# The order of the operations on four engines changes in the steps of attention and in the last two pairs

## The chip, the core and the metric

The kernel runs on one core of a Trainium2 chip, as one program in one launch. A core has a matrix engine (TensorE, PE in the profile, its weight loads as PEld), a vector engine (VectorE, DVE), an activation engine (ScalarE, ACT), a general engine (GpSimd, POOL) and a queue that issues transfers (SyncE, SP). Each runs its own instructions in the order in which they are written and meets the others only through semaphores. The metric is the device time of one launch, in microseconds (us).

## The reference

32 images of 3x64x64 become 16 tokens each, by a patch embedding (five shifted copies, layer norm, a product of 3840 by 192). 128 text tokens are appended, which makes 32 sequences of 144 tokens of 192 numbers. Then come two residual layers:

```
h = concat([embed(x), txt], axis=1)                    # 32 x 144 x 192
h = h + attention(layernorm(h))                        # 12 heads of 64, causal over 144
h = h + moe(layernorm(h))                              # 8 experts, 2 of them per token, capacity 864

attention: Q, K, V = W x;  softmax((Q K^T + mask) / 8) V;  W_O
moe:       softmax(x Wr) -> top 2 -> place in the expert by a running count over all tokens,
           tokens past the capacity fall out;  gelu(x w1 + b1) w2 + b2, weighted sum
```

## The kernel before

Matrix products are made with fp16 halves: a number is split into a high and a low fp16 part, and a product is the sum of two or three products of parts. So nearly every value passes through ACT (which rounds the high part, functions `high`, `cast`, `high_a`, `high_r`) and DVE or POOL (which subtract it and keep the rest, `low`, `low_p`, `low_a`, `low_r`).

The program has three stages: the embedding, up to about 92 us; attention, from 93.6 to 607.5 us; and the experts, from there to the end.

Attention works on 18 pairs: the first two hold the image tokens, the other 16 two text sequences each. It is a software pipeline. A step `s` runs at the same time the projections of pair `s` (`item(0, n)`, ten of them), the scores, softmax and value products of pair `s-1` (`scores(1, d)`, `transpose_p(1, u)`, `pv(1, u)`, with u from 0 to 7), the output projection of pair `s-2` (`transpose_a(2, j, z)`, `merge(2, j)`), the router of pair `s-3` (`transpose_r`, `router`, `count`) and the scatter of pair `s-4` (`send`). The first argument of a function is how many pairs it lies behind.

Within a step each engine's order is a list that is written out by hand, one list for each of `step_pe`, `step_dve`, `step_act` and `step_pool`. There are two lists for each: one for the steps 1 to 16 (and what exists of it in the steps -1 and 0), and one for step 17, called `TAIL`, which finishes the last two pairs together. Nothing else sets the order: no scheduler moves an instruction.

What an operation waits for stands in its function as `wait(engine, name, value)`. The ones that matter here:

- `item(0, n)` writes one of two PSUM banks in turn. `item(0, 0)` waits for `evac_x` on ACT (L1484), which copies the transposed input out of the bank that `transpose_x` (L704) wrote; later items wait for `low(0, n-2)` on DVE (L960, L964), which follows `high(0, n-2)` on ACT (L1413, L1417).
- `transpose_a(2, j, 1)` on PE (L792) reuses the PSUM bank of `transpose_a(2, j, 0)` and waits for its copy `evac_a` on ACT (L1492). `transpose_a(2, 1, 0)` waits for `logits` on DVE (L1070). `merge(2, j)` (L803) waits for `evac_a(2, 1)` on DVE (L1015).
- `rowmax` on DVE (L922) waits for a pair of `scores` (L725, L732); `exps` on ACT (L1430) waits for `rowmax`; `cast` (L1448) and `cast_i` (L1440) on ACT, `low_p` (L1606) and `low_i` (L1599) on POOL, `transpose_p` (L744, L745, L748), `evac` on DVE (L932) and `pv` (L767 to L774) follow in a chain.
- `send` on POOL (L1655) issues an indirect transfer of 128 rows each and waits for `send_to` on DVE (L1250), the end of a chain of small DVE operations (`pick`, `slot`, `fill`, `address`, ...).
- Small DVE operations that the prediction names: `norm_h` (L1059, two instructions), `one_hot` (L1120), `next_ids` (L1233), `start_at` (L1147), `fill` (L1215, L1216, L1219).

Of the kernel before, what the change touches and what calls it, by code (L numbers as in the profile page):

```python
# [75 lines left out]
def build(nc, x, txt, gam, bet, wemb, bemb, wq, wk, wv, wo, wr, w1, b1, w2, b2, out):  # L76
# [4 lines left out]
    with ExitStack() as ctx:  # L81
# [590 lines left out]
        def step_pe(pe, s, par):  # L672
# [185 lines left out]
            if s < TAIL:  # L858
# [40 lines left out]
            else:
                scores(1, 0); transpose_a(2, 0, 0); transpose_p(2, 6); pv(2, 5); item(0, 0); transpose_p(2, 7); transpose_a(2, 0, 1); pv(2, 6)  # L900
                scores(1, 1); pv(2, 7); transpose_r(3); transpose_p(1, 0); item(0, 1); transpose_p(1, 1); pv(1, 0); scores(1, 2)
                router(3); item(0, 2); transpose_p(1, 2); transpose_a(2, 1, 0); pv(1, 1); transpose_p(1, 3); item(0, 3); scores(1, 3)
                transpose_a(2, 1, 1); pv(1, 2); pv(1, 3); merge(2, 0); merge(2, 1); transpose_p(1, 4); item(0, 4); transpose_p(1, 5)
                scores(0, 0); item(0, 5); count(3); pv(1, 4); transpose_p(1, 6); transpose_a(1, 0, 0); item(0, 6); pv(1, 5)
                transpose_p(1, 7); scores(0, 1); transpose_a(1, 0, 1); pv(1, 6); pv(1, 7); item(0, 7); transpose_r(2); transpose_p(0, 0)
                transpose_p(0, 1); item(0, 8); router(2); pv(0, 0); scores(0, 2); transpose_a(1, 1, 0); pv(0, 1); item(0, 9)
# [5 lines left out]
        def step_dve(v, ch, s, par):  # L912
# [376 lines left out]
            if s < TAIL:  # L1289
                low(1, 9)  # L1290
                norm_h(3)
                both(4)
# [32 lines left out]
                low(0, 3)
                evac(1, 0)
                rowmax(1, 4)
                low(0, 4)
                rowmax(1, 5)
# [8 lines left out]
                low(0, 6)
                one_hot(3)
                marks(3)  # L1340
                total(3)
                inv(1, 0)
                inv_total(3)
                place_img(5, 5)
# [18 lines left out]
            else:  # L1363
                norm_h(3); both(4); low(1, 9); rowmax(1, 0); rowmax(1, 1); inv(2, 2); evac(2, 6); norm(2, 2)
                pick(4); inv_both(4); evac(2, 7); evac_a(2, 0); fill(4); slot(4); start_at(3); rowmax(1, 2)
                rowmax(1, 3); inv(2, 3); evac(1, 0); norm(2, 3); low(0, 0); evac(1, 1); address(4); next_ids(4)
                send_to(4); place_img(4, 0); rowmax(1, 4); logits(3); rowmax(1, 5); top(3); place_img(4, 1); low(0, 1)
                evac(1, 2); inv(1, 0); evac(1, 3); norm(1, 0); top_at(3); shift(3); chosen(3); place_img(4, 2)
                one_hot(3); place_img(4, 3); rowmax(1, 6); evac_a(2, 1); rowmax(1, 7); low(0, 2); low(0, 3); inv(1, 1)
                total(3); norm(1, 1); inv_total(3); place_img(4, 4); shares(3); place_img(4, 5); both(3); inv_both(3)  # L1370
                residual(2); evac(1, 4); stats2(2); fill(3); aggr2(2); low(0, 4); rowmax(0, 0); rowmax(0, 1)
                counted(3); var_h(2); evac(1, 5); evac(1, 6); norm_h(2); low(0, 5); inv(1, 2); evac(1, 7)
# [673 lines left out]
```

## Time and profile before

| | us |
|---|---|
| median of three runs (lowest, highest) | 829.93 (829.52, 830.57) |
| the profiled execution, its own time | 829.61 |
| its span, first to last instruction | 827.5 |
| TensorE busy in the span | 730.3 |
| VectorE busy in the span | 646.9 |
| attention, steps 4 to 16 | 180.4 to 529.7 |
| attention, step 17 (last two pairs) | 529.7 to 607.5 |

The profiled execution's time lies 0.32 us under the median of the runs and 2.1 us over its span. A step is counted here from the start of its first `scores` matmul to that of the next step. Matmuls overlap: in a run without waits a matmul starts before the modelled end of the one ahead, so waits on PE are read from the distance of starts, compared with the distance of the same two operations where nothing is waited for.

### The profile page before, as it was taken

The page shows a single profiled execution, that of the slowest core. Times are in us where ns is not written, and L with a number is a line of the kernel's source. Part 1 is how long each engine was busy: PE and PEld are TensorE (multiplying, and loading weights), DVE is VectorE, ACT ScalarE, POOL GpSimd, SP SyncE. Part 2 cuts the span into 40 slices and gives each one's busy share as a digit, 9 for nine tenths or more (in the row PEclk, how much of TensorE's full clock was granted, in tenths as well). Part 3 has the DMA queues.
Part 4 walks back from the last instruction along what each step waited for, and adds up shares of the span by engine and source line. Part 5 has one row for each costly group of instructions (what it writes and reads, how often), then busy time and mean ns, then how long its engine had stood idle before and what let it go on. Part 6 is the DMA issues. An engine that isn't in the chain of part 4 may idle for free.

```text
span 827.5 us, 25417 instructions
## 1 busy us (share of the span) xinstructions
PE 730.3 (88%) x9539; PEld 606.4 (73%) x9539; DVE 646.9 (78%) x1848; ACT 591.1 (71%) x1383; POOL 511.0 (62%) x612
## 2 busy tenths in 40 slices
PE   3599489999999999999999999988507999999995
PEld 3599357888788888888888888876404777777774
DVE  6884378899999999999999999999653666666651
ACT  1866268888788888788888888876245767777761
POOL 7846425566577877677776777766660444445455
PEclk9799799999999999999999999999857999999998
DMA  8944113111012212121211214410005666665333
GB/s 281 232 131 90 47 59 105 36 38 39 14 45 51 57 27 53 49 54 39 57 49 48 49 43 101 122 41 16 26 3 162 136 144 147 144 146 94 34 31 35
DMA packets 97035, 63.60 MB, mean 77 GB/s; under 512 B 48047, under 2 KB 91548, under 8 KB 96657
## 3 DMA queue, kind: packets, MB, share of 16 engines
q1 hardware_dynamic: 85648, 51.24, 24.1%
q0 software_dynamic: 11264, 10.74, 8.2%
q8 instruction: 76, 1.25, 0.7%
q14 instruction: 47, 0.38, 0.2%
HBM read 39.60 MB, written 24.15 MB: 77 GB/s over the span
## 4 chain that ended last, share of the span: by engine, by line
PE 59%; DVE 13%; ACT 8%; issue 6%; POOL 2%; DMA 1%; POOLq 0%; ACTq 0%; DVEq 0%; SPq 0%
PE pj L686 9%; PE po L803 7%; PE pj L692 6%; PE pj L1829 5%; PE po L1847 4%; PE sps L725 4%; PE ptp L1847 4%; PE ops L1829 3%; DVE xn L1059 3%; PE po L792 2%; PE ptp L744 2%; PE ops L767 2%; PE ptp L745 2%; DVE nm L922 2%; PE sps L732 2%
## 5 line engine op out<-in xcount | busy, mean ns | idle before, releaser
L1936 POOL DMA_INDIRECT out<-y,tok x56 | 90.7, 1620 | 112.7 <-DVE y L1904 80.6
L1606 POOL TENSOR_TENSOR pl<-p,ph 128x384 f16<-128x384 f32 x144 | 131.8, 918 | 39.1 <-ACT ph L1448 37.3
L1430 ACT ACTIVATE p<-sps,nm 128x144 f32<-128x144 f32 (+1 forms) x432 | 129.3, 390 | 18.6 <-DVE nm L922 17.4
L1915 DVE TENSOR_TENSOR h<-g,h 128x432 f16<-128x432 f32 x96 | 58.4, 608 | 69.4 <-ACT h L1866 69.0
L686 PE MATMUL pj<-xt,wqkvh 128*128 128x256 f16 x648 | 107.3, 275 | 3.6 <-ACT xt L1484 1.6
L1655 POOL DMA_INDIRECT xg_d<-rows,sli x64 | 66.3, 1035 | 44.8 <-DVE sli L1250 34.6
L932 DVE COPY pt<-ptp 128x896 f16<-128x896 f16 (+1 forms) x144 | 85.8, 606 | 2.8 <-PE ptp L748 1.4
L960 DVE SCALAR_TENSOR_TENSOR qk<-pj,qk 128x512 f16<-128x512 f32 x108 | 73.4, 680 | 15.9 <-ACT qk L1413 15.1
L922 DVE TENSOR_REDUCE nm<-sps 128x3 f32<-128x432 f32 (+1 forms) x144 | 81.8, 589 | 2.4 <-PE sps L732 2.3
L686 PE MATMUL pj<-xt,wqkvl 128*128 128x256 f16 x432 | 83.1, 274 | 0.0
L1448 ACT ACTIVATE ph<-p 128x384 f16<-128x384 f32 x144 | 74.4, 537 | 11.1 <-PE ptp L748 9.3
L1615 POOL TENSOR_TENSOR a<-a 128x384 f16<-128x384 f32 x72 | 65.7, 913 | 18.5 <-ACT a L1458 17.6
L1413 ACT ACTIVATE qk<-pj 128x512 f16<-128x512 f32 x108 | 66.8, 619 | 13.5 <-PE pj L686 13.5
L686 PEld LDWEIGHTS pj<-xt,wqkvh 128*128 128x128 f16 x648 | 58.5, 98 | 16.7 <-ACT xt L1484 7.0
L803 PE MATMUL po<-woh,at 128*128 128x192 f16 x432 | 61.7, 252 | 5.4 <-DVE at L1015 5.4
L1861 ACT ACTIVATE g<-pj,b1t 128x432 f32<-128x432 f32 x64 | 39.3, 614 | 35.5 <-PE pj L1829 34.6
L744 PE MATMUL ptp<-ident,ph 128*128 128x128 f16 x432 | 62.8, 219 | 0.2
L745 PE MATMUL ptp<-ident,pl 128*128 128x128 f16 x432 | 62.7, 219 | 0.0
L1866 ACT ACTIVATE h<-g 128x432 f16<-128x432 f32 x96 | 54.0, 563 | 3.4
L803 PE MATMUL po<-wol,at 128*128 128x192 f16 x216 | 54.4, 252 | 0.0
L773 PE MATMUL ops<-v,pt 128*128 128x65 f16 x432 | 54.0, 192 | 0.1
L774 PE MATMUL ops<-v,pt 128*128 128x65 f16 x432 | 54.0, 193 | 0.0
(251 smaller groups left out, 2394.0 us busy)
## 6 DMA issues: line engine op xcount, KB each, us to landing
stage<-in_L_ffn_w SPq DMA_DIRECT2D x16, 384.0 KB, 6.5
xg_d<-zbuf SPq DMA_DIRECT2D x8, 588.0 KB, 6.2
xg<-xg_d SPq DMA_DIRECT2D x8, 588.0 KB, 4.3
stage<-in_L_ffn_w SPq DMA_DIRECT2D x8, 576.0 KB, 6.1
out<-h SPq DMA_DIRECT2D x36, 96.0 KB
vi<-vimg_d SPq DMA_DIRECT2D x192, 16.2 KB
hin<-in_txt SPq DMA_DIRECT2D x16, 192.0 KB, 2.9
hres<-in_txt SPq DMA_DIRECT2D x16, 192.0 KB, 3.0
```

The costliest lines, as they stand in the source:

```text
L686: mm = pe.matmul(bank[:, t * 256:(t + 1) * 256], (wqkvh, wqkvl)[w][:, b, c:c + P], xt[:, q, e, :], start=i == 0, stop=i == 4)
L744: pe.transpose(bank[:, r * P:(r + 1) * P], ph[:, u % 2, r, :], ident[:, :])
L745: mm = pe.transpose(bank[:, (3 + r) * P:(4 + r) * P], pl[:, u % 2, r, :], ident[:, :])
L803: mm = pe.matmul(po[:, j * D:(j + 1) * D], at[:, j, z, c, :], w[:, c, :], start=n == 0, stop=n == 17)
L922: v.tensor_reduce(nm[:, u % 2, :], sps[u % 2][:, 0:3 * SEQ].rearrange("p (r c) -> p r c", r=3)[:, :, lo:SEQ], X, ALU.max, negate=True).the ...
L932: v.tensor_copy(pt[:, u % 2, 0:n, :], ptp[u % 2][:, 0:n * P].rearrange("p (n c) -> p n c", n=n)).then_inc(S["ptv"], 1)
L960: v.scalar_tensor_tensor(qk[:, q, 1, n, :, :, IT:SEQ], bank[:, :].rearrange("p (t j c) -> p t j c", t=2, j=2), 1.0 / WS, qk[:, q, 0, n, :, ...
L1413: a.activation(qk[:, q, 0, n, :, :, IT:SEQ], bank[:, :].rearrange("p (t j c) -> p t j c", t=2, j=2), ACT.Copy, scale=1.0 / WS).then_inc(S[ ...
L1430: i = a.activation(p32[:, u % 2, r, lo:SEQ], sps[u % 2][:, r * SEQ + lo:(r + 1) * SEQ], ACT.Exp, bias=nm[:, u % 2, r:r + 1])
L1448: a.activation(ph[:, u % 2, :, :], p32[:, u % 2, :, IT:SEQ], ACT.Copy).then_inc(S["phd"], 1)
L1606: g.tensor_tensor(pl[:, u % 2, :, :], p32[:, u % 2, :, IT:SEQ], ph[:, u % 2, :, :], ALU.subtract).then_inc(S["pll"], 1)
L1936: g.indirect_dma_start(out, bass.IndirectOffsetOnAxis(ap=tok[0:n, 1 - par, u, :], axis=0), y2[0:n, 1 - par, u, :], None, compute_op=ALU.ad ...
```

## The change

The same operations are issued with the same operands; only the eight lists are written in another order. For the steps up to 16 the lists of PE, DVE, ACT and POOL change at a few places; for step 17 they are rewritten over their first four fifths. The embedding, the SP list, the waits inside the functions and the experts are as before. The step lists of the diff, and one line of a step-17 list as an example:

```diff
 step_pe, s < TAIL
                 transpose_p(2, 7)
+                item(0, 2)
                 transpose_a(2, 0, 1)
-                item(0, 2)
...
                 transpose_p(1, 0)
+                transpose_p(1, 1)
                 transpose_a(2, 1, 0)
                 scores(1, 2)
-                transpose_p(1, 1)
...
+                pv(1, 0)
                 merge(2, 0)
-                pv(1, 0)
...
+                transpose_x(-1)
                 count(3)
-                transpose_x(-1)
 step_dve, s < TAIL
                 both(4)
+                pick(4)
+                rowmax(1, 0)
+                rowmax(1, 1)
                 inv_both(4)
                 place_img(5, 0)
-                rowmax(1, 0)
-                rowmax(1, 1)
-                pick(4)
+                slot(4)
+                address(4)
                 start_at(3)
-                slot(4)
+                low(0, 0)
                 fill(4)
-                address(4)
-                low(0, 0)
...
                 inv(1, 1)
+                low(0, 8)
                 norm(1, 1)
-                low(0, 8)
 step_act, s < TAIL
                 high_r(3)
+                high(0, 0)
                 exps(1, 0)
-                high(0, 0)
                 evac_a(2, 0)
...
                 cast(1, 6)
+                cast_i(1, 6)
                 high_a(1, 1)
-                cast_i(1, 6)
+                high(0, 9)
                 cast_i(1, 7)
+                evac_x(-1)
                 cast(1, 7)
-                high(0, 9)
-                evac_x(-1)
 step_pool, s == TAIL (one line of nine)
-                low_p(1, 4); low_p(1, 5); low_i(1, 4); low_i(1, 5); send(4, 1, 0); send(4, 1, 1); low_a(1, 0); low_p(1, 6)
+                send(4, 1, 0); send(4, 1, 1); low_p(1, 4); low_i(1, 4); low_p(1, 5); low_i(1, 5); low_a(1, 0); low_p(1, 6)
```

First place, PE at the start of a step (here of step 9). `L748` ends a `transpose_p`, `L792` is `transpose_a(2, 0, 1)`, the four rows of `L686` are `item(0, 2)`, `L725` begins `scores(1, 1)`. Before:

```order
L748 MATMUL ptp<-ident,pi 128x128
L792 MATMUL po<-ident,a 128x128 x6
L686 MATMUL pj<-xt,wqkvh 128x256 x3
L686 MATMUL pj<-xt,wqkvl 128x256 x2
L686 MATMUL pj<-xt,wqkvh 128x256 x3
L686 MATMUL pj<-xt,wqkvl 128x256 x2
L725 MATMUL sps<-qk 128x144 x18
```

Now:

```order
L748 MATMUL ptp<-ident,pi 128x128
L686 MATMUL pj<-xt,wqkvh 128x256 x3
L686 MATMUL pj<-xt,wqkvl 128x256 x2
L686 MATMUL pj<-xt,wqkvh 128x256 x3
L686 MATMUL pj<-xt,wqkvl 128x256 x2
L792 MATMUL po<-ident,a 128x128 x6
L725 MATMUL sps<-qk 128x144 x18
```

The ten matmuls of `item(0, 2)` moved ahead of the six transposes of `transpose_a(2, 0, 1)`.

Second place, ACT at the turn from step 8 to step 9. `L1417` is `high(0, 9)`, `L1484` is `evac_x`, `L1501` is `high_r` and opens the step, `L1430` is `exps`, `L1413` is `high(0, n)`, `L1492` is `evac_a(2, 0)`. Before:

```order
L1458 ACTIVATE a<-a 128x384
L1440 ACTIVATE pi<-p 128x48 x2
L1448 ACTIVATE ph<-p 128x384
L1417 ACTIVATE v<-pj 128x6x64
L1484 ACTIVATE xt<-pj 128x2x3x128
L1501 ACTIVATE rows<-xn 128x2x192
L1430 ACTIVATE p<-sps,nm 128x144 x3
L1413 ACTIVATE qk<-pj 128x4x128
L1492 ACTIVATE at<-po 128x768
```

Now:

```order
L1440 ACTIVATE pi<-p 128x48
L1458 ACTIVATE a<-a 128x384
L1417 ACTIVATE v<-pj 128x6x64
L1440 ACTIVATE pi<-p 128x48
L1484 ACTIVATE xt<-pj 128x2x3x128
L1448 ACTIVATE ph<-p 128x384
L1501 ACTIVATE rows<-xn 128x2x192
L1413 ACTIVATE qk<-pj 128x4x128
L1430 ACTIVATE p<-sps,nm 128x144 x3
L1492 ACTIVATE at<-po 128x768
```

`high(0, 9)` and `evac_x` moved ahead of the last `cast` (L1448), and `high(0, 0)` ahead of the first `exps`.

Third place, POOL in step 17 around the four `send` of pair 13. `L1606` is `low_p`, `L1599` is `low_i`, `L1615` is `low_a`, `L1655` is `send`. Before:

```order
L1606 TENSOR_TENSOR pl<-p,ph 128x384 x2
L1599 TENSOR_TENSOR pi<-p,pi 128x48
L1615 TENSOR_TENSOR a<-a 128x384
L1655 DMA xg_d<-rows,sli 6912x196 x2
L1606 TENSOR_TENSOR pl<-p,ph 128x384 x2
L1599 TENSOR_TENSOR pi<-p,pi 128x48 x2
L1655 DMA xg_d<-rows,sli 6912x196 x2
L1615 TENSOR_TENSOR a<-a 128x384
```

Now:

```order
L1655 DMA xg_d<-rows,sli 6912x196 x2
L1606 TENSOR_TENSOR pl<-p,ph 128x384
L1599 TENSOR_TENSOR pi<-p,pi 128x48
L1606 TENSOR_TENSOR pl<-p,ph 128x384
L1599 TENSOR_TENSOR pi<-p,pi 128x48
L1615 TENSOR_TENSOR a<-a 128x384
L1655 DMA xg_d<-rows,sli 6912x196 x2
L1606 TENSOR_TENSOR pl<-p,ph 128x384
L1599 TENSOR_TENSOR pi<-p,pi 128x48
L1606 TENSOR_TENSOR pl<-p,ph 128x384
L1599 TENSOR_TENSOR pi<-p,pi 128x48
L1615 TENSOR_TENSOR a<-a 128x384
```

The sends moved ahead of the big subtractions, and no two `low_p` stand next to each other any more: a small `low_i` lies between them.

## Rows read from the trace of the kernel before

**Rows 1.** Windows of five steps: length; busy PE, PEld, DVE, ACT, POOL; clock; DMA.

```profile
206.90:234.78 27.88, 26.42 (x406) 22.52 (x403) 25.52 (x79) 22.60 (x64) 15.86 (x25) 1.00 0.14 32
...
287.59:314.01 26.42, 26.28 (x405) 22.52 (x403) 24.86 (x79) 22.65 (x64) 19.98 (x29) 1.00 0.20 50
...
340.41:368.61 28.20, 26.50 (x404) 22.51 (x402) 26.94 (x91) 22.72 (x64) 20.05 (x29) 1.00 0.18 44
...
395.02:422.07 27.05, 26.27 (x404) 22.50 (x402) 25.35 (x79) 22.56 (x64) 20.30 (x30) 1.00 0.22 57
...
529.69:607.54 77.85, 56.94 (x866) 48.26 (x863) 63.64 (x213) 43.69 (x121) 53.07 (x71) 0.90 0.17 44
```

**Rows 2.** Timeline of PE, steps 8 and 9: start, length, instructions, idle time before.

```profile
300.17 0.41 PE L732 MATMUL sps<-maskt,identd 64*128 64x384 bf16 x4
300.51 0.23 PE L744 MATMUL ptp<-ident,ph 128*128 128x128 f16 x1
...
314.58 0.41 PE L732 MATMUL sps<-maskt,identd 64*128 64x384 bf16 x4
315.01 0.50 PE L686 MATMUL pj<-xt,wqkvh 128*128 128x256 f16 x3
...
318.65 0.22 PE L745 MATMUL ptp<-ident,pl 128*128 128x128 f16 x1
318.71 0.22 PE L748 MATMUL ptp<-ident,pi 128*128 128x128 f16 x1
319.04 0.51 PE L792 MATMUL po<-ident,a 128*128 128x128 f16 x6
```

**Rows 3.** Timeline of ACT at the start of step 9.

```profile
314.15 0.80 ACT L1484 ACTIVATE xt<-pj 128x768 f16<-128x768 f16 x1
...
316.87 0.93 ACT L1430 ACTIVATE p<-sps,nm 128x144 f32<-128x144 f32 x3 [0.26 <-DVE nm L922]
317.68 0.61 ACT L1413 ACTIVATE qk<-pj 128x512 f16<-128x512 f32 x1
318.15 0.83 ACT L1492 ACTIVATE at<-po 128x768 f16<-128x768 f16 x1
```

**Rows 4.** Waits of PE in steps 4 to 16: total us, times, longest.

```profile
PE po L792 <- ACT at L1492: 3.6, 5, 1.0
PE po L792 <- DVE lg L1070: 1.9, 2, 0.9
```

**Rows 5.** Waits of PE in the whole span: two of the first steps.

```profile
PE pj L686 <- ACT xt L1484: 1.6, 2, 0.9
...
PE pj L704 <- DVE v L964: 1.2, 3, 0.8
```

**Rows 6.** Timeline of DVE in step 17: two long small instructions, one idle time.

```profile
544.71 2.49 DVE L1120 TENSOR_TENSOR oh<-iota,ix 128x32 f16<-128x32 f32 x1
...
565.26 3.33 DVE L1233 TENSOR_SCALAR tid<-tid 128x2 f32<-128x2 f32 x1
...
575.68 1.12 DVE L922 TENSOR_REDUCE nm<-sps 128x3 f32<-128x432 f32 x2 [0.67 <-PE sps L732]
```

**Rows 7.** Timeline of POOL beside those two instructions.

```profile
545.32 1.81 POOL L1606 TENSOR_TENSOR pl<-p,ph 128x384 f16<-128x384 f32 x2
...
564.82 1.04 POOL L1655 DMA_INDIRECT xg_d<-rows,sli  x1 [2.29 <-DVE sli L1250]
...
567.63 0.92 POOL L1606 TENSOR_TENSOR pl<-p,ph 128x384 f16<-128x384 f32 x1
```

**Rows 8.** Timeline of PE in step 17: two merges' starts, and what follows the second.

```profile
548.44 0.26 PE L803 MATMUL po<-woh,at 128*128 128x192 f16 x1 [2.05 <-DVE at L1015]
...
571.80 0.34 PE L803 MATMUL po<-woh,at 128*128 128x192 f16 x1 [2.74 <-DVE at L1015]
...
574.65 0.73 PE L725 MATMUL sps<-qk 64*128 64x144 f16 x18
```

**Rows 9.** Window of the second merge in step 17, columns as in rows 1.

```profile
571.80:575.57 3.77, 3.77 (x41) 3.23 (x41) 3.03 (x12) 1.75 (x7) 1.78 (x3) 0.65 0.06 17
```

More of the change, by code:

```diff
@@ L903, in step_pe @@
[L903 to L906, printed above, removed]
@@ L1322, in step_dve @@
                 top(3)
+                evac(1, 0)
+                low(0, 3)
+                low(0, 4)
+                rowmax(1, 4)
+                rowmax(1, 5)
                 top_at(3)
                 place_img(5, 3)
[L1325 to L1329, printed above, removed]
                 evac_a(2, 1)
@@ L1336, in step_dve @@
                 shift(3)
+                low(0, 6)
+                inv(1, 0)
                 chosen(3)
[L1338 to L1344, printed above, removed]
                 evac(1, 2)
@@ L1363, in step_dve @@
             else:
[L1364 to L1372, printed above, removed]
-                norm(1, 2); pick(3); start_at(2); rowmax(0, 2); evac_a(1, 0); rowmax(0, 3); inv(1, 3); slot(3)
@@ L1374, in step_dve @@
-                norm(1, 3); low(0, 6); address(3); evac(0, 0); send_to(3); evac(0, 1); logits(2); low(0, 7)
-                top(2); next_ids(3); top_at(2); shift(2); chosen(2); rowmax(0, 4); rowmax(0, 5); inv(0, 0)
-                one_hot(2); norm(0, 0); low(0, 8); evac_a(1, 1); low(0, 9); evac(0, 2); total(2); place_img(4, 6)
-                inv_total(2); shares(2); both(2); inv_both(2); fill(2); next_ids(2); rowmax(0, 6); rowmax(0, 7)
-                residual(1); stats2(1); evac(0, 3); aggr2(1); evac(0, 4); var_h(1); inv(0, 1); counted(2)
@@ L1379, in step_dve @@
-                norm(0, 1); evac(0, 5); pick(2); start_at(1); norm_h(1); slot(2); address(2); evac(0, 6)
-                inv(0, 2); send_to(2); norm(0, 2); evac_a(0, 0); evac(0, 7); inv(0, 3); norm(0, 3); logits(1)
+                norm_h(3); low(1, 9); rowmax(1, 0); rowmax(1, 1); inv(2, 2); evac(2, 6); norm(2, 2); both(4)
+                pick(4); inv_both(4); evac(2, 7); slot(4); fill(4); address(4); start_at(3); send_to(4)
+                next_ids(4); place_img(4, 0); place_img(4, 1); rowmax(1, 2); rowmax(1, 3); evac_a(2, 0); inv(2, 3); evac(1, 0)
@@ new lines, in step_dve @@
+                norm(2, 3); evac(1, 1); low(0, 0); rowmax(1, 4); logits(3); rowmax(1, 5); top(3); place_img(4, 2)
+                top_at(3); low(0, 1); evac(1, 2); inv(1, 0); evac(1, 3); norm(1, 0); chosen(3); shift(3)
+                one_hot(3); evac_a(2, 1); place_img(4, 3); place_img(4, 4); rowmax(1, 6); rowmax(1, 7); low(0, 2); low(0, 3)
+                place_img(4, 5); total(3); inv_total(3); place_img(4, 6); residual(2); shares(3); stats2(2); both(3)
+                aggr2(2); inv_both(3); var_h(2); fill(3); low(0, 4); rowmax(0, 0); inv(1, 1); evac(1, 4)
@@ new lines, in step_dve @@
+                norm(1, 1); rowmax(0, 1); counted(3); evac(1, 5); norm_h(2); low(0, 5); evac(1, 6); inv(1, 2)
+                evac(1, 7); norm(1, 2); evac_a(1, 0); rowmax(0, 2); rowmax(0, 3); inv(1, 3); pick(3); norm(1, 3)
+                slot(3); low(0, 6); address(3); evac(0, 0); send_to(3); evac(0, 1); logits(2); start_at(2)
+                top(2); next_ids(3); top_at(2); shift(2); chosen(2); one_hot(2); rowmax(0, 4); rowmax(0, 5)
+                inv(0, 0); low(0, 7); norm(0, 0); evac_a(1, 1); evac(0, 2); low(0, 8); low(0, 9); total(2)
@@ L1381, in step_dve @@
+                rowmax(0, 6); rowmax(0, 7); inv_total(2); shares(2); residual(1); evac(0, 3); stats2(1); evac(0, 4)
+                inv(0, 1); aggr2(1); norm(0, 1); var_h(1); counted(2); evac(0, 5); both(2); pick(2)
+                norm_h(1); evac(0, 6); inv(0, 2); inv_both(2); norm(0, 2); slot(2); evac_a(0, 0); evac(0, 7)
+                fill(2); address(2); start_at(1); send_to(2); inv(0, 3); next_ids(2); norm(0, 3); logits(1)
                 top(1); top_at(1); shift(1); chosen(1); one_hot(1); total(1); inv_total(1); shares(1)
@@ L1528, in step_act @@
                 cast(1, 1)
+                high(0, 2)
                 cast_i(1, 0)
-                high(0, 2)
                 cast_i(1, 1)
```

65 lines of the change are left out of this document (37 added, 28 removed).

## The prediction

> **What bounds the kernel now.** I read the windows by step first. The reader is to see that the steady step of attention is TensorE's: in step 8 PE is busy 26.28 of 26.42 us, DVE 24.86, ACT 22.65, POOL 19.98 [rows 1]. So an order can win only what PE waits, and it may lose when DVE, the next engine, is made late by more than the 1.56 us that it has over. Second, some steps are longer though their PE work is the same: step 5 by 27.88 - 26.42 = 1.46 us, step 10 by 1.78, step 12 by 0.63; step 14 is another like 10, step 16 another like 12. Third, step 17 is of another kind: 77.85 us, PE busy 56.94 (and at a granted clock of 0.90 in the mean), DVE 63.64. There the last two pairs have too little work beside them, and chains from engine to engine set the time.
>
> The timeline of PE then shows the waits inside a regular step, by the distance of starts [rows 2]. From the last matmuls of `scores` to the next operation it is 0.34 us where a transpose follows (300.17 to 300.51) and 0.43 where `item(0, 0)` follows (314.58 to 315.01): 0.09 of waiting. Transposes follow each other in 0.06 (318.65 to 318.71), but from the last one to `transpose_a(2, 0, 1)` it is 0.33: 0.27 of waiting. ACT's timeline says for what: `evac_x` ends at 314.15 + 0.80 = 314.95 and the item starts 0.06 later; `evac_a(2, 0)` ends at 318.15 + 0.83 = 318.98 and the transpose starts 0.06 later [rows 3]. The list of PE's waits over steps 4 to 16 holds almost only this same place: five longer waits for ACT's copy, 3.6 us, and two for `logits`, 1.9 us [rows 4].
>
> **The change part by part.** No instruction is added or removed, none gets another shape, and no transfer moves on SP; the cost of every edit is a wait that goes or comes. All sums are against the profiled execution, 829.61 us (span 827.5), which lies 0.32 under the median of the runs.
>
> *Regular steps.* `item(0, 2)`, ten matmuls, now stands between the transposes and `transpose_a(2, 0, 1)`. It takes over a microsecond, four times the wait of 0.27. It needs `low(0, 0)` on DVE instead. Before, `high(0, 0)` ended at 317.68 + 0.61 = 318.29; now it stands ahead of `exps(1, 0)`, where ACT sat idle for 0.26 us until `rowmax` was done [rows 3], so it ends by about 317.4 and `low(0, 0)` by about 318.2 to 318.6, against 318.77 (318.71 + 0.06) when PE would want the item. `exps(1, 0)` then starts about 0.1 later, and `evac_a(2, 0)` some 0.3 earlier. The 0.09 ahead of `item(0, 0)` goes too: `evac_x` is moved ahead of a `cast`, and `transpose_x` ahead of `count`. `low(0, 8)`, for which `transpose_x` waits, is moved ahead of `norm(1, 1)` on DVE. The other exchanges on PE (`transpose_p(1, 1)` ahead of `transpose_a(2, 1, 0)`, `pv(1, 0)` ahead of `merge(2, 0)`) put 0.4 us of ready work before two places that hardly wait now; I count 0.04 for them. Sum 0.27 + 0.09 + 0.04 = 0.40 us a step, over steps 4 to 16: 13 x 0.40 = 5.2 us. From both sides: 0 if each wait comes back elsewhere in the step, and 5.2 + 13 x 0.1 if a few more hundredths go. I take 5.2, since the covers are several times the waits and DVE keeps more than a microsecond. If the cover fails (`low(0, 0)` late), the step loses what the item waits, at most the 0.27 that it had before.
>
> *Longer steps.* In 5, 10, 12, 14 and 16 the step is 1.46 + 2 x 1.78 + 2 x 0.63 = 6.3 us longer than regular [rows 1]. In 10 and 14 `place_img` on DVE came ahead of `rowmax(1, 0)` and so held `exps` and `evac_a(2, 0)`: the longer waits for ACT, of up to 1.0 us [rows 4]. It now comes after `rowmax`, and the item covers the rest: 0.6 each. The waits for `logits` in the same two steps, 1.9 together, are behind `place_img` work that stays; `transpose_p(1, 1)` covers some 0.2 net of what PE arrives earlier. In 12 and 16 `norm_h` is long; the item covers it in part, but waits itself for `low(0, 0)`: 0.25 each. In 5 half of the excess, 0.7, is the same place, the other half is `item(0, 1)` behind a long `counted`, which stays. Sum: 1.2 + 0.2 + 0.5 + 0.7 = 2.6, bounds 0.5 and 5.
>
> *First steps.* While the pipeline fills, PE waits for `evac_x` (1.6 us in two waits) and for `low(0, 8)` ahead of `transpose_x` (1.2 in three) [rows 5]. One of the two long ones lies before any other pair exists and stays (0.9); the rest, 0.7 + 1.2, is what moving `evac_x` and `low(0, 8)` each ahead of one operation shortens. I take 1.5 for steps 1 to 3, most of it and step 3's wait of the kind of the 0.27; bounds 0.5 and 2.5.
>
> *Step 17.* Two DVE instructions of 32 and 2 columns, `one_hot(3)` and `next_ids(3)`, take 2.49 and 3.33 us [rows 6]. Each ends within 0.1 us of the end of a run of big POOL operations: the two `low_p` end at 545.32 + 1.81 = 547.13 and `one_hot` at 547.20; the run of a `send`, `low_p`, `low_a`, `low_p` lasts from 564.82 to 567.63 + 0.92 = 568.55, and `next_ids` ends at 568.59 [rows 6, 7]. So a small DVE instruction that comes while POOL runs big ones back to back is held to the end of the run. Behind each stood `evac_a(_, 1)` on DVE, for which a `merge` on PE waited 2.05 and 2.74 us [rows 8]; after the second the clock was granted at 0.65, between the levels of 1.2 and 2.4 GHz, for 3.77 us [rows 9], which cost a further 3.77 x 0.35 = 1.3.
> In the new POOL list no `low_p` follows a `low_p`, and the sends of pair 13 lie ahead. `one_hot(3)` is then held for one big operation (0.92) rather than to the end of two: gain 1.2, bounds 0 and 2.3. Ahead of the release `next_ids(3)` has a send, a `low_a` and a `low_p`, one operation less: gain 0.9, bounds 0 and 3.2. With that the second merge may keep the clock, as the first did after 2.05 us: half of 1.3, 0.7. Against it, the late part of pair 15's small work (`inv_both(2)`, `fill(2)`, `next_ids(2)`) leaves the gap in which DVE waited for PE anyway (0.67 us idle were left there, [rows 6]) and goes into the last stretch, where DVE is late: a loss of 0.8, up to 2 if `fill` is held. Sum 1.2 + 0.9 + 0.7 - 0.8 = 2.0 gained, bounds -4 (a hold as long as 3.33 lands in a new place, plus 0.8) and +6. The chain behind the last value product (merge, residual, norm, router, sends) keeps its order.
> The Trainium skill, in "SBUF — State Buffer", section "Who interferes with whom", says that VectorE and GpSimd share one pair of ports, and that whoever issues first has it for the whole instruction while the other fully blocks. The trace agrees that one blocks, but holds of 2.49 and 3.33 us go over several POOL instructions of 0.9 to 1.04, which the rule does not say. By the rule alone a hold would end with the first of them and splitting the runs would gain nothing.
>
> *Sum.* 5.2 + 2.6 + 1.5 + 2.0 = 11.3, so 829.6 - 11.3 = 818.3 us.
>
> **The rivals.** (1) *Step 17 gives it back.* The steps win their 9.3, but small instructions are held at other places: the list of step 17 has some fifteen of them in new positions. For it: POOL is busy 53.07 of 77.85 us there. Against: the runs are shorter. One hold of 3.33 and the 0.8: 829.6 - 9.3 + 4.1 = 824.4.
> (2) *The waits move.* PE's waits reappear at the next exchange with DVE, which has 1.56 us over in a step and is spread unevenly. Then half of the regular gain and 1 each of the longer and first steps stay, step 17 even: 829.6 - 2.6 - 2 = 825.0.
> (3) *Holds last for one POOL instruction only*, and the two long ones had another cause: splitting the runs gains nothing, the 0.8 stays as a loss: 829.6 - 9.3 + 0.8 = 821.1. The ends of the two rows speak against it. This is the skill's rule named above.
> (4) *Slower: DVE is held in every step.* `one_hot(3)`, `chosen(3)`, `start_at(3)` and `fill(4)` stand elsewhere in the step and meet other POOL work. Step 12 shows the price: DVE is busy 25.35 against 24.86, and the step is 0.63 longer [rows 1]. It decides from a hold of about half a microsecond more per step ahead of an `evac` or `low`. 13 x 0.63 = 8.2, and nothing won elsewhere: 837.8. Against: most of them moved behind `rowmax` or `stats2`, where DVE waits for PE.
>
> **How the numbers follow.** Forecast 0.58, (1) 0.15, (2) 0.13, (3) 0.07, (4) 0.07. The forecast's own range is 814 to 822 (step 17 within 4 us). With (1) to (3) the range is 812 to 826. A change under 0.2% (1.7 us) can't be told from none here. All but (4) and the weak end of (1) and (2) are faster by more than that: 0.90; the same 0.04; slower 0.06.
>
> **What would show it.** Right: regular steps of about 26.0 us with PE's starts at `transpose_a(2, 0, 1)` 0.06 after the matmul ahead and `item(0, 0)` 0.34 after `scores`; steps 10 and 14 under 27.5; no DVE instruction of two columns over 2 us in step 17, its length about 75.8, the second merge under 2 us. Wrong: steps that stay at 26.4 with a new wait for DVE's `low` or `evac`; or a step 17 of over 78.

## The result, and the profile after

The changed kernel takes 819.82 us in the median of four runs (819.10 to 820.19); the kernel before took 830.25 beside it. The ratio is 0.9862, 95% interval 0.984 to 0.9885: 10.4 us faster by the medians. The prediction was 818.3, range 812 to 826. The profiled execution took 819.58, its span is 817.7, 9.8 less than before.

Windows of the changed kernel by step (5, 8, 10, 12, 17), columns as in [rows 1]:

```profile
204.38:231.11 26.73, 26.31 (x405) 22.60 (x403) 25.56 (x80) 22.30 (x64) 15.83 (x25) 1.00 0.15 33
283.02:308.98 25.96, 25.96 (x404) 22.59 (x401) 25.02 (x79) 22.42 (x64) 19.85 (x29) 1.00 0.21 51
334.95:361.97 27.02, 26.25 (x406) 22.59 (x403) 26.63 (x91) 22.64 (x64) 19.81 (x29) 1.00 0.19 48
387.93:414.47 26.54, 26.13 (x405) 22.59 (x403) 25.75 (x79) 22.39 (x64) 20.82 (x30) 1.00 0.21 53
519.49:597.68 78.19, 56.44 (x866) 47.58 (x863) 63.41 (x212) 43.48 (x121) 52.71 (x71) 0.90 0.16 44
```

Every step from 1 to 16 is shorter: the regular one by 0.45 us, step 5 by 1.15, step 10 by 1.18, step 12 by 0.52. Step 17 is not: 78.19 after 77.85.

PE at the start of step 8 of the changed kernel, to be held against [rows 2]:

```profile
283.60 0.41 PE L732 MATMUL sps<-maskt,identd 64*128 64x384 bf16 x4
283.94 0.50 PE L686 MATMUL pj<-xt,wqkvh 128*128 128x256 f16 x3
...
287.64 0.22 PE L748 MATMUL ptp<-ident,pi 128*128 128x128 f16 x1
287.69 0.49 PE L686 MATMUL pj<-xt,wqkvh 128*128 128x256 f16 x3
...
288.57 0.38 PE L686 MATMUL pj<-xt,wqkvl 128*128 128x256 f16 x2
288.79 0.50 PE L792 MATMUL po<-ident,a 128*128 128x128 f16 x6
```

`item(0, 0)` follows `scores` in 0.34 us (0.43 before), the next operation follows the transposes in 0.05 (0.33 before), and `transpose_a(2, 0, 1)` follows the item without a wait. What is left in the step are four gaps of about 0.1 us, one ahead of each `scores`; they stand at the same length in the kernel before, whatever operation lies in front, so the new order has not touched them. ACT beside it, against [rows 3]:

```profile
285.24 0.60 ACT L1413 ACTIVATE qk<-pj 128x512 f16<-128x512 f32 x1 [0.62 <-PE pj L686]
285.74 0.92 ACT L1430 ACTIVATE p<-sps,nm 128x144 f32<-128x144 f32 x3
286.53 0.83 ACT L1492 ACTIVATE at<-po 128x768 f16<-128x768 f16 x1
```

`high(0, 0)` now comes first, and `exps` no longer waits for `rowmax`. The copy `evac_a(2, 0)` ends at 287.36, before the transposes of PE do (287.69): 1.43 us before its own transpose starts. The list of PE's waits over steps 4 to 16 has lost the 3.6 us for ACT of [rows 4], and the waits for `logits` went from 1.9 to 1.1. The first of these two rows is new: in steps 5, 12 and 16 `item(0, 2)` itself waits for `low(0, 0)`, 0.3 to 0.4 us each:

```profile
PE pj L686 <- DVE qk L960: 1.1, 3, 0.4
PE po L792 <- DVE lg L1070: 1.1, 2, 0.7
```

In step 17 `one_hot(3)` takes 0.19 us instead of 2.49 and `next_ids(3)` 0.15 instead of 3.33 [rows 6]. But two other small instructions of DVE are held as long, `place_img(4, 3)` (L1277) and `shift(2)` (L1096):

```profile
535.08 0.19 DVE L1120 TENSOR_TENSOR oh<-iota,ix 128x32 f16<-128x32 f32 x1
535.30 0.56 DVE L1015 COPY at<-po 128x768 f16<-128x768 f16 x1
535.78 3.17 DVE L1277 TENSOR_TENSOR ohpa<-ohimg,posa 128x16 f32<-128x16 f32 x1
...
555.94 0.15 DVE L1233 TENSOR_SCALAR tid<-tid 128x2 f32<-128x2 f32 x1
...
556.42 3.35 DVE L1096 TENSOR_TENSOR dl<-mx 128x16 f32<-128x16 f32 x1
```

POOL beside the first of them:

```profile
535.78 0.93 POOL L1606 TENSOR_TENSOR pl<-p,ph 128x384 f16<-128x384 f32 x1
536.65 0.29 POOL L1599 TENSOR_TENSOR pi<-p,pi 128x48 f16<-128x48 f32 x1
536.88 0.92 POOL L1606 TENSOR_TENSOR pl<-p,ph 128x384 f16<-128x384 f32 x1
537.75 0.28 POOL L1599 TENSOR_TENSOR pi<-p,pi 128x48 f16<-128x48 f32 x1
537.99 0.91 POOL L1615 TENSOR_TENSOR a<-a 128x384 f16<-128x384 f32 x1
```

The hold lasts from 535.78 to 538.95, POOL's run from 535.78 to 538.90: five instructions. Neither of the two small `low_i` between the big ones lets DVE in. It is not always so. In a run of the same five instructions 12 us earlier, a small instruction of DVE was held for one `low_p` alone and the next ones went through beside the `low_i`. DVE, then POOL:

```profile
524.69 0.89 DVE L1241 TENSOR_SCALAR ov<-pk 128x4 f32<-128x4 f32 x1
525.49 0.16 DVE L1147 TENSOR_TENSOR base<-ipre,tb 128x16 f32<-128x16 f32 x1
```

```profile
524.64 0.91 POOL L1606 TENSOR_TENSOR pl<-p,ph 128x384 f16<-128x384 f32 x1
525.51 0.28 POOL L1599 TENSOR_TENSOR pi<-p,pi 128x48 f16<-128x48 f32 x1
525.76 0.91 POOL L1615 TENSOR_TENSOR a<-a 128x384 f16<-128x384 f32 x1
```

The long holds of step 17 differ from this one in where they began. `one_hot(3)` and `next_ids(3)` in the kernel before and `shift(2)` now began inside a `send`, 0.36, 0.44 and 0.65 us behind its start, and `place_img(4, 3)` as a `send` ended. In steps 4 to 17 of these two traces, 71 small instructions of DVE (of the norm, the router and the placement) began inside a big subtraction of POOL and were held; 64 of these holds ended with that one subtraction. No run here tests whether the `send` is what makes a hold long.

The amount of holding did not change. Each instruction of DVE in step 17 was set against the median duration of its line and shape in the trace before; what is above it sums to 12.3 us before and 12.6 after.

Behind the second hold stood `low(0, 7)`, for which PE's `item(0, 9)` waited, then a merge at a lowered clock; the rows of [rows 8] have these in their place:

```profile
561.70 1.14 PE L692 MATMUL pj<-wqkvh,xt 128*128 128x384 f16 x3 [2.44 <-DVE v L964]
...
563.27 0.37 PE L803 MATMUL po<-woh,at 128*128 128x192 f16 x1
```

Two windows follow, against [rows 9]: `merge(1, 0)` with the `scores(0, 3)` behind it, at a granted clock of 0.81, between 1.2 and 2.4 GHz, and the last two merges up to `count(1)`, at 0.79.

```profile
563.27:566.33 3.06, 3.06 (x42) 2.60 (x40) 0.93 (x3) 1.23 (x5) 2.18 (x4) 0.81 0.03 8
582.87:587.72 4.85, 4.11 (x36) 3.80 (x37) 0.67 (x2) 0.00 (x0) 2.79 (x3) 0.79 0.14 43
```

### The profile page after: what moved, and what is told of

Same layout as the page of the kernel before. It is cut to its first block and busy times, and to the rows that moved or that the text cites. A ratio compares the mean times of both kernels' runs of the same rounds, so it can differ in the third digit from the quotient of the medians.

```text
span 817.7 us, 25417 instructions
## 1 busy us (share of the span) xinstructions
PE 725.8 (89%) x9539; PEld 607.0 (74%) x9539; DVE 645.1 (79%) x1848; ACT 587.3 (72%) x1383; POOL 510.5 (62%) x612
## 5 line engine op out<-in xcount | busy, mean ns | idle before, releaser
L1606 POOL TENSOR_TENSOR pl<-p,ph 128x384 f16<-128x384 f32 x144 | 131.0, 916 | 51.1 <-ACT ph L1448 50.2
L1430 ACT ACTIVATE p<-sps,nm 128x144 f32<-128x144 f32 (+1 forms) x432 | 129.4, 391 | 17.4 <-DVE nm L922 15.2
L686 PE MATMUL pj<-xt,wqkvh 128*128 128x256 f16 x648 | 107.6, 275 | 4.6 <-DVE qk L960 3.4
L1655 POOL DMA_INDIRECT xg_d<-rows,sli x64 | 66.2, 1034 | 43.9 <-DVE sli L1250 33.6
L922 DVE TENSOR_REDUCE nm<-sps 128x3 f32<-128x432 f32 (+1 forms) x144 | 81.7, 589 | 3.3 <-PE sps L732 3.1
L686 PE MATMUL pj<-xt,wqkvl 128*128 128x256 f16 x432 | 83.2, 275 | 0.0
L960 DVE SCALAR_TENSOR_TENSOR qk<-pj,qk 128x512 f16<-128x512 f32 x108 | 72.1, 681 | 13.1 <-ACT qk L1413 13.1
L1413 ACT ACTIVATE qk<-pj 128x512 f16<-128x512 f32 x108 | 65.1, 627 | 22.5 <-PE pj L686 22.4
L1448 ACT ACTIVATE ph<-p 128x384 f16<-128x384 f32 x144 | 75.5, 550 | 7.7 <-PE ptp L748 6.7
L686 PEld LDWEIGHTS pj<-xt,wqkvh 128*128 128x128 f16 x648 | 57.7, 98 | 21.4 <-DVE qk L960 9.4
L1615 POOL TENSOR_TENSOR a<-a 128x384 f16<-128x384 f32 x72 | 65.8, 914 | 10.6 <-ACT a L1458 10.3
L744 PE MATMUL ptp<-ident,ph 128*128 128x128 f16 x432 | 60.9, 219 | 1.1 <-DVE pt L932 0.8
L745 PE MATMUL ptp<-ident,pl 128*128 128x128 f16 x432 | 60.8, 219 | 0.0
L772 PE MATMUL ops<-v,pt 128*128 128x65 f16 x432 | 53.9, 193 | 0.5 <-DVE pt L932 0.3
L773 PE MATMUL ops<-v,pt 128*128 128x65 f16 x432 | 54.0, 192 | 0.0
L774 PE MATMUL ops<-v,pt 128*128 128x65 f16 x432 | 54.0, 193 | 0.0
```

The source lines that it names most:

```text
L686: mm = pe.matmul(bank[:, t * 256:(t + 1) * 256], (wqkvh, wqkvl)[w][:, b, c:c + P], xt[:, q, e, :], start=i == 0, stop=i == 4)
L922: v.tensor_reduce(nm[:, u % 2, :], sps[u % 2][:, 0:3 * SEQ].rearrange("p (r c) -> p r c", r=3)[:, :, lo:SEQ], X, ALU.max, negate=True).the ...
L960: v.scalar_tensor_tensor(qk[:, q, 1, n, :, :, IT:SEQ], bank[:, :].rearrange("p (t j c) -> p t j c", t=2, j=2), 1.0 / WS, qk[:, q, 0, n, :, ...
L1430: i = a.activation(p32[:, u % 2, r, lo:SEQ], sps[u % 2][:, r * SEQ + lo:(r + 1) * SEQ], ACT.Exp, bias=nm[:, u % 2, r:r + 1])
L1448: a.activation(ph[:, u % 2, :, :], p32[:, u % 2, :, IT:SEQ], ACT.Copy).then_inc(S["phd"], 1)
L1606: g.tensor_tensor(pl[:, u % 2, :, :], p32[:, u % 2, :, IT:SEQ], ph[:, u % 2, :, :], ALU.subtract).then_inc(S["pll"], 1)
```

## The experiments

All ratios are to the kernel before, with 95% intervals. Lengths of steps, waits on PE and sums of holds are worked out from the starts in each run's own trace. Regular steps repeat to some 0.02 us within a trace, so it tells more than the medians do.

**The steps alone** (`a_steps`): the changed lists for steps up to 16, the old ones for step 17. **Step 17 alone** (`b_tail`): the opposite. As an outline of the first:

```diff
 if s < TAIL: (lists of PE, DVE, ACT, POOL as changed)
 else:
-    the changed lists of step 17
+    the lists of step 17 as before
```

> The new lists for the steps up to 16, the old lists for step 17, on all four engines. Theory (all that was won was won in the steps, step 17 came out even): attention's steps -1 to 16 last 10.2 us less than before, as in the changed kernel, step 17 about 77.8 us as before, so about 819.5 us. Rival (the two parts need each other, since the first steps of the long list find POOL and DVE in another phase): step 17 over 79 or under 76 us.

> The old lists for the steps up to 16, the new lists for step 17. Theory (step 17's new order is worth nothing by itself): steps 4 to 16 as before (26.4 us each), step 17 78.2 us, about 830.5 us in all. Rival (the new order of step 17 gains its 2 us when it starts from the old phase): step 17 about 76 us, 828 us.

Measured: 819.29 us, 0.9855 (0.9825 to 0.9886), and 831.03 us, 0.9993 (0.9976 to 1.001). Step 17 is 77.93 and 79.16. So the whole gain is that of the steps, and the new order of step 17 is worth nothing. Its length is no exact measure: with the old lists it was 77.85 to 77.93 in three profiled executions and longer in two more (last section), with the new ones 78.19 to 79.16 in four.

**What the item on PE does** (`c_item`, `c2_item_only`): the first exchange of the diff undone in the changed kernel, and done alone in the kernel before.

```diff
 changed kernel, step_pe        kernel before, step_pe
-item(0, 2)                     -transpose_a(2, 0, 1)
 transpose_a(2, 0, 1)            item(0, 2)
+item(0, 2)                     +transpose_a(2, 0, 1)
```

> The changed kernel with one exchange of the step lists undone: on PE, transpose_a(2, 0, 1) stands ahead of item(0, 2) again; ACT, DVE, POOL and step 17 stay new. Theory A (the prediction's): the item covers PE's wait of 0.27 for ACT's evac_a(2, 0). Without the cover that wait is back in thirteen steps, 13 x 0.27 = 3.5 us: regular steps of about 26.2, about 823.3. Theory B (ACT's earlier evac_a, with high(0, 0) ahead of exps, is the cure and the item covers nothing more): evac_a(2, 0) is ready 1.4 us before the transpose in the new kernel, the item itself takes over a microsecond, so without it 0.1 to 0.2 of the 0.27 could be left at most; regular steps stay at 25.96 to 26.05 and the time at 819.8 to 821.

> The kernel before with one exchange alone: on PE, item(0, 2) ahead of transpose_a(2, 0, 1) in the steps up to 16; all other lists old. Theory A (the item covers the wait, and low(0, 0) is there in time): regular steps 26.42 - 0.27 = 26.15, time 830.2 - 3.5 = 826.7. Theory B (low(0, 0), which DVE writes behind place_img, slot, fill and address and which needs ACT's late high(0, 0), is late too): the wait moves to the item, 0.1 to 0.3 of it, and the time stays at 829 to 831.

Measured: 820.54 us, 0.9875 (0.984 to 0.991), and 831.17 us, 1.0014 (0.9996 to 1.0032). Theory B in both. PE in the first kernel, then in the second:

```profile
288.64 0.22 PE L748 MATMUL ptp<-ident,pi 128*128 128x128 f16 x1
288.70 0.50 PE L792 MATMUL po<-ident,a 128*128 128x128 f16 x6
```

```profile
293.18 0.22 PE L748 MATMUL ptp<-ident,pi 128*128 128x128 f16 x1
293.53 0.50 PE L686 MATMUL pj<-xt,wqkvh 128*128 128x256 f16 x3
```

Without the item in front, the transpose follows in 0.06, and the regular step stays at 25.96. With the item alone, PE waits at the item for `low(0, 0)` what it waited at the transpose, 0.35 - 0.05 = 0.30, and most steps are 26.42 or 26.43. The item helps only where other things are late: without it step 5 is 0.36 longer, 12 and 16 are 0.21 longer each. Together that is 0.8 us.

**What brings the copy forward** (`q_high`, `r_rowmax`): two exchanges alone, each in the kernel before.

```diff
 step_act (q_high)              step_dve (r_rowmax)
+high(0, 0)                     +rowmax(1, 0)
 exps(1, 0)                     +rowmax(1, 1)
-high(0, 0)                      inv_both(4)
 evac_a(2, 0)                    place_img(5, 0)
                                -rowmax(1, 0)
                                -rowmax(1, 1)
```

> The kernel before with one exchange alone, on ACT in the steps up to 16: high(0, 0) ahead of the first exps. high(0, 0) goes where ACT sat idle for 0.26, so evac_a(2, 0) comes about 0.26 earlier though exps comes 0.2 later. Theory A: the same 0.26 a step, regular steps 26.16 and about 830.2 - 3.4 = 826.8; the steps 10 and 14, whose rowmax is held by place_img, gain no more than the others. Theory B (evac_a(2, 0) needs rowmax earlier, and exps 0.2 later makes new waits for the casts of pair 1): regular steps 26.3 to 26.45, about 829 to 830.

> The kernel before with one exchange alone, on DVE in the steps up to 16: rowmax(1, 0) and rowmax(1, 1) ahead of inv_both(4) and place_img(5, 0). ACT's first exps waited 0.26 for rowmax; with it ACT reaches evac_a(2, 0) 0.26 earlier. Theory A (that wait of ACT is what PE's 0.27 ahead of transpose_a(2, 0, 1) came from): regular steps 26.42 - 0.26 = 26.16, steps 10 and 14 (where place_img held rowmax) a further 0.5 to 0.7 each; 13 x 0.26 + 1.2 = 4.6, so about 825.6. Theory B (it needs the item on PE or high(0, 0) on ACT): regular steps stay within 0.05 of 26.42, only 10 and 14 get shorter, about 829.

Measured: 825.19 us, 0.9926 (0.9902 to 0.995), and 828.28 us, 0.9964 (0.9947 to 0.998). The regular step is 26.12 and 26.20 (26.41 before), theory A in both. Either exchange alone takes away most of the 0.27; ACT's takes all of it. PE and ACT with ACT's exchange:

```profile
291.43 0.22 PE L748 MATMUL ptp<-ident,pi 128*128 128x128 f16 x1
291.48 0.50 PE L792 MATMUL po<-ident,a 128*128 128x128 f16 x6
```

```profile
289.23 0.58 ACT L1413 ACTIVATE qk<-pj 128x512 f16<-128x512 f32 x1
289.71 0.92 ACT L1430 ACTIVATE p<-sps,nm 128x144 f32<-128x144 f32 x3
290.50 0.83 ACT L1492 ACTIVATE at<-po 128x768 f16<-128x768 f16 x1
```

`high(0, 0)` stands where ACT was idle for 0.26 [rows 3], and there is no idle time ahead of `exps`.

Of the steps 10 and 14, `r_rowmax` took only 0.16 and 0.22, no more than of a regular one, against its theory A. Its trace shows why. The wait for ACT's copy in these steps, 0.74 and 0.28 before, is gone (0.18 is left at an item in step 10), so `place_img` did hold the copy up. But the wait for `logits` behind it grew, from 0.94 to 1.24 and from 0.95 to 1.10. In step 10 before, in `r_rowmax` and in the changed kernel:

```profile
353.68 0.51 PE L792 MATMUL po<-ident,a 128*128 128x128 f16 x6 [0.94 <-DVE lg L1070]
352.51 0.51 PE L792 MATMUL po<-ident,a 128*128 128x128 f16 x6 [1.24 <-DVE lg L1070]
347.44 0.51 PE L792 MATMUL po<-ident,a 128*128 128x128 f16 x6 [0.73 <-DVE lg L1070]
```

**The end of the step** (`x_undo`): the changed kernel with the exchanges around `evac_x` undone.

```diff
 step_act                step_pe              step_dve
+high_a(1, 1)           -transpose_x(-1)      inv(1, 1)
 cast_i(1, 6)            count(3)            -low(0, 8)
-high_a(1, 1)           +transpose_x(-1)      norm(1, 1)
-high(0, 9)                                  +low(0, 8)
 cast_i(1, 7)
-evac_x(-1)
 cast(1, 7)
+high(0, 9)
+evac_x(-1)
```

> The changed kernel with the end of the step as before on three engines, in the steps up to 16: ACT's evac_x last, behind cast(1, 7) and high(0, 9); PE's transpose_x behind count; DVE's low(0, 8) behind norm(1, 1). Step 17 stays new. Theory A (as predicted, these exchanges are what took the 0.09 ahead of item(0, 0) and the waits of the first steps for evac_x and low(0, 8)): regular steps 25.96 + 0.09 = 26.05, steps 1 to 3 longer by 1.0 to 1.9 together, 819.8 + 1.2 + 1.5 = 822.5. Theory B (the first steps' gain has the same source as that of the regular ones, ACT's earlier evac_a(2, 0), and so stays): regular steps 26.0 to 26.1, steps 1 to 3 within 0.4 of the changed kernel's, 820.5 to 821.5.

Measured: 822.14 us, 0.9903 (0.9886 to 0.992). The regular step is 26.05: the 0.09 ahead of `item(0, 0)` is back, as theory A says. Steps 1 to 3 grow by 0.58 together, less than the 1.0 to 1.9 of theory A and a little more than the 0.4 of theory B. Steps 5, 10 and 14, not expected, are longer by 0.40 to 0.45.

**The two new holds of step 17** (`f_img`, `e_shift`): in the changed kernel, DVE's `place_img(4, 3)` goes between instructions that read what PE wrote, and `place_img(4, 4)` later; or the four small instructions around `shift(2)` go behind `evac_a(1, 1)`.

```diff
 step 17, DVE (f_img)
-inv(1, 0); evac(1, 3); norm(1, 0); chosen(3); shift(3)
+inv(1, 0); place_img(4, 3); evac(1, 3); norm(1, 0); chosen(3); shift(3)
-one_hot(3); evac_a(2, 1); place_img(4, 3); place_img(4, 4); rowmax(1, 6); rowmax(1, 7); low(0, 2)
+one_hot(3); evac_a(2, 1); rowmax(1, 6); rowmax(1, 7); place_img(4, 4); low(0, 2)
 step 17, DVE (e_shift)
-top(2); next_ids(3); top_at(2); shift(2); chosen(2); one_hot(2); rowmax(0, 4); rowmax(0, 5)
-inv(0, 0); low(0, 7); norm(0, 0); evac_a(1, 1); evac(0, 2)
+top(2); top_at(2); rowmax(0, 4); rowmax(0, 5)
+inv(0, 0); low(0, 7); norm(0, 0); evac_a(1, 1); next_ids(3); shift(2); chosen(2); one_hot(2); evac(0, 2)
```

> The changed kernel, with place_img(4, 3) in DVE's list of step 17 moved up between inv(1, 0) and evac(1, 3), where POOL has just begun a send, and place_img(4, 4) behind rowmax(1, 7). Theory: its hold of 3.16 us goes, rowmax(1, 6) and low(0, 2) come 3 us earlier, item(0, 4) on PE loses its wait of 1.35 us; since PE has other waits behind, step 17 is shorter by 1.3 to 3 us, about 817.8 us. Rival: the hold falls on one_hot(3) or place_img(4, 3) at its new place, and step 17 stays at 78.2.

> The changed kernel, with next_ids(3), shift(2), chosen(2) and one_hot(2) in DVE's list of step 17 moved behind evac_a(1, 1), out of POOL's run of a send, low_a and two low_p. Theory (a small DVE instruction with both inputs in SBUF that meets a run of POOL is held to the run's end, 3.35 us at shift(2), and the merge of pair 16 waits behind it): no DVE instruction there over 1 us, evac_a(1, 1) about 3 us earlier, merge(1, 0) at full clock; step 17 shorter by 2.5 to 4 us, about 816.5 us. Rival (the hold moves on to the next small instruction, or the chain behind the last pair sets the end anyway): step 17 within 0.5 us of 78.2, about 819.8 us.

Measured: `f_img` 816.56 us, 0.9825 (0.9798 to 0.9851), step 17 76.02, 2.17 shorter than in the changed kernel. `e_shift` 817.94 us, 0.9842 (0.9815 to 0.9869), step 17 76.55, 1.64 shorter and less than expected. There the last merge comes 2.96 us earlier in the step, but from it to `count(1)` it takes 6.18 instead of 4.85, at a lower clock:

```profile
579.60:585.78 6.18, 5.44 (x36) 4.97 (x37) 0.67 (x2) 0.00 (x0) 2.78 (x3) 0.61 0.11 33
```

**Both of them** (`g_both`), the two edits above together.

> The changed kernel with both earlier moves of step 17 on DVE: next_ids(3), shift(2), chosen(2), one_hot(2) behind evac_a(1, 1), and place_img(4, 3) and (4, 4) behind the two evac. Theory A (each long hold is the local delay of the chain behind it, and they add): 819.8 - 1.9 - 3.3 = 814.6, step 17 near 74.5. Theory B (the hold that is taken away comes back at another small instruction, or PE's lower clock at the end of step 17 eats it, as in the move of shift alone): no better than the move of place_img alone, 816 to 817, step 17 near 76.

Measured: 814.06 us, 0.9799 (0.9773 to 0.9826), step 17 73.56. Theory A: the moves add, and the sum of holds falls from 12.6 to 7.8 us. It beats both kernels, the changed one by some 5 us (0.9799 against 0.9862). `shift(2)` and `next_ids(3)` in their new place, and the merge that was late:

```profile
555.35 0.54 DVE L1015 COPY at<-po 128x768 f16<-128x768 f16 x1
555.81 0.36 DVE L1233 TENSOR_SCALAR tid<-tid 128x2 f32<-128x2 f32 x1
556.09 0.16 DVE L1096 TENSOR_TENSOR dl<-mx 128x16 f32<-128x16 f32 x1
```

```profile
556.32:558.81 2.49, 2.49 (x41) 2.10 (x40) 1.60 (x5) 2.25 (x8) 2.02 (x3) 1.00 0.08 22
```

`merge(1, 0)` and `scores(0, 3)` need 2.49 us at full clock, where they took 3.06 at 0.81, and 3.77 at 0.65 before the change [rows 9]. This holds in more than one profile: with `shift(2)` held and the new lists of DVE and POOL it is 3.06 to 3.58 us in five, with the hold gone 2.49 in three (`e_shift`, `g_both`, and `i_lowa` below). In the same five the last merges take 4.85 to 5.12 us up to `count(1)`, in the same three 5.78 to 6.18: part of the gain goes back there.

**POOL's order in step 17** (`h_pool`): the changed kernel with POOL's old list there (the third place of the change, reversed).

> The changed kernel with POOL's step-17 list alone as before (low_p next to low_p, the sends of pair 13 behind them); all else new. Theory A (the order of the big POOL operations, low_i between them and the sends earlier, shortens the holds of DVE): the holds get longer, step 17 grows by 1 to 3 us, 821 to 823. Theory B (a low_i between does not end a hold, and the holds depend only on which small DVE instruction comes while POOL is in a run; the total of 12.5 us stays): step 17 within 0.8 of 78.2, time 819 to 820.6. If place_img(4, 3) falls outside a run by the shift, a gain of up to 2.

Measured: 822.25 us, 0.9898 (0.9867 to 0.993), step 17 80.37, 2.2 longer. The number is that of theory A, the reason is not: the holds sum to 10.6 us, less than the 12.6 of the changed kernel, and `place_img(4, 3)`, which now begins 0.07 us behind the start of a `send`, takes 0.17 instead of 3.17. Up to `merge(1, 0)` the two kernels differ by 0.1. Then `low_a(0, 2)` too stands behind a `send` that waits for DVE, and `low_a(0, 3)` behind both; `transpose_a(0, 1, 1)` comes 0.8 later, and from the last merge to `count(1)` it takes 6.28 instead of 4.85:

```profile
581.66 0.80 PE L792 MATMUL po<-ident,a 128*128 128x128 f16 x6 [2.64 <-POOL a L1615]
```

```profile
583.11:589.39 6.28, 5.54 (x36) 5.06 (x37) 0.67 (x2) 0.00 (x0) 2.77 (x3) 0.60 0.11 33
```

**One wait more** (`i_lowa`): `g_both` with `low_a(0, 3)` ahead of the two sends, the wait that `h_pool` showed.

```diff
 step 17, POOL
-low_a(0, 2); send(2, 0, 0); send(2, 0, 1); low_a(0, 3)
+low_a(0, 2); low_a(0, 3); send(2, 0, 0); send(2, 0, 1)
```

> The kernel with both moves on DVE in step 17 and one more on POOL there: low_a(0, 3) ahead of send(2, 0, 0) and send(2, 0, 1). PE's transpose_a(0, 1, 1) waits 2.51 us for low_a(0, 3), which stands behind these two sends (571.49 to 573.80) and ends at 574.74; the values that it subtracts are there at about 571.9, so it could end at about 572.9. Theory A: the transpose comes 1.5 to 1.9 earlier, the merges behind it too and at a better clock after the shorter wait: step 17 at about 71.5 to 72, time 814.1 - 1.8 = 812.3 or a little less. Theory B (the end of step 17 is set by another chain, ACT's copy or the small DVE instructions of pair 14 that are held by low_a): 813.3 to 814.5.

Measured: 814.56 us, 0.9803 (0.9782 to 0.9824), no different from `g_both` and nearer to theory B; step 17 is 72.95 in its profile. The transpose came 0.94 earlier in the step, not 1.5 to 1.9, since it now waits for ACT's copy of the one before it; of that 0.31 was lost again in the last merges, at a clock of 0.62:

```profile
573.82 0.82 PE L792 MATMUL po<-ident,a 128*128 128x128 f16 x6 [1.38 <-ACT at L1492]
```

```profile
575.29:581.38 6.09, 5.35 (x36) 4.89 (x37) 0.67 (x2) 0.00 (x0) 3.89 (x4) 0.62 0.12 36
```

## Why the prediction was right, and where it was not

The time was right within 1.5 us, but its terms were not all right. That the sum came so near is in part luck: the steps up to 16 won 0.9 more than forecast, and step 17 was 2.3 worse.

*Regular steps.* Predicted 13 x 0.40 = 5.2, measured 13 x 0.45 = 5.9. The places were right: 0.28 at the transpose, 0.09 at `item(0, 0)` and 0.02 at `transpose_a(2, 1, 0)`; the remaining 0.06 lies in no one place. The reason for the 0.27 was wrong. The prediction has the item cover the wait; the runs show that ACT's copy itself comes in time, by `high(0, 0)` in the idle time of ACT or by an earlier `rowmax`. That `evac_a(2, 0)` would come some 0.3 earlier stood in the prediction; it did not set this against the wait of 0.27, which it equals.

*Longer steps.* Predicted 2.6, measured 5.9 - 3.6 = 2.3 over the regular ones (before, they were 5.9 longer and not 6.3, since step 14 is 1.3 longer and not 1.78). By step, 10 and 14 won 1.5 together where 1.4 was forecast, step 5 0.7 as forecast, 12 and 16 only 0.15 of 0.5. The reason given for 10 and 14 was not enough (of the waits of [rows 4], the one of 1.0 is in step 5; theirs are 0.74 and 0.28). `r_rowmax` shows that with `rowmax` ahead of `place_img` the wait moves to `logits` and nothing is won beyond the regular gain; the changed kernel's waits for `logits` are shorter, 0.73 and 0.32. What brought `logits` forward is shown only in part: undoing the exchanges around `evac_x` lengthens these two by 0.7 beyond the regular steps, and all five together by 0.8. Undoing the item takes back 0.8, in steps 5, 12 and 16; if the two add, 0.7 was not tested apart.

*First steps.* Predicted 1.5, measured 2.0. The wait for `evac_x` went from 1.6 to 0.9 and those for `low(0, 8)` from 1.2 to 0.5 [rows 5], close to what was expected. But undoing these moves gives back only 0.58 of it, though most of the two waits returns (1.5 and 0.9), so most of the gain in the filling pipeline hangs on other exchanges; on which was not tried.

*Step 17* is the step of the prediction that failed: a gain of 2.0 was forecast, and it lost 0.3; its own sign of being wrong, a step 17 of over 78, came true. The two holds that were forecast to shorten did go. That a hold can go over several POOL instructions was right (3.17 over five; rival 3, by which none does, falls by this). That every small instruction is held to the end of the run was too general: most holds last for one big instruction. What failed is the conclusion that splitting the runs with `low_i` shortens the long holds, and that the fifteen small instructions in new places cost 0.8. Two of them were held as long: 3.0 and 3.2 us for the 2.3 and 3.2 that went. Rival 1 had this mechanism, at 824.4; it happened at a smaller price, since the first new hold stood ahead of `item(0, 4)`, which waited only 1.35. `g_both` shows that it is the cause: with the two new holds taken out of the way, step 17 is 4.6 us shorter, and then the order would have brought more than was forecast. That the second merge keeps its clock where the wait ahead is short was right in kind: 3.77, 3.06 and 2.49 us at 0.65, 0.81 and 1.00. But the length of a wait does not settle it alone. Ahead of the first merges the wait is 2.05 us in the kernel before and 2.04 in `q_high`, which has the same lists there; they ran at 1.00 in the one and at 0.63 in the other.

Rivals 2 and 4 did not happen: DVE is busy 25.02 us in step 8 against 24.86, inside a step of 25.96, and in the regular steps no new wait appeared.

## What to carry to other kernels

Before an exchange that covers a wait is given the credit, look at whether what was waited for also came earlier: undo the one and do the other alone. A wait that goes can also come back at the next one, as at `logits` in `r_rowmax`. A small instruction that is held was cured here by its own place, among instructions that read PE's results or behind the copy that PE waits for. Another order of the engine that holds it moved the holds to other instructions, as in the change itself, or took one away and brought waits of its own, as in `h_pool`; after any reordering look for where the hold landed. In a stretch with many gaps a wait that is removed can come back as a lower clock, as in `e_shift` and `i_lowa`; such a stretch is judged by several runs and not by one profile.
